# Half tiles turned in mid-projection, value bias added by VectorE, and half a chain pair around the last rotation

## What was changed

The bias matmul that ended each value projection is gone: the bias lies in all 128 rows of `bv_sb`, and VectorE evicts the projection and adds it in one instruction (`stored`, formerly a copy by ScalarE); its place in VectorE's order is written out. For the tiles 4 to 11, the first half is turned at the end of group n + 2 and the second in the middle of the projection of group n + 3; norms and statistics of these tiles come one group earlier. The first half of the first feed-forward pair's first pass stands ahead of the last rotation and its second half behind it; the first group of batches then has only the second pass (16 steps of two matmuls). Loads of the tiles 4 to 7 wait for one key weight less.

```diff
+FIRST_SPLITS = (16, 16, 19, 22, 25, 28, 30, 32)
 def _turns(g):
-    first = {7: [(4, 0), (4, 1)], 8: [(5, 0), (5, 1)], 9: [(6, 0), (6, 1)], 10: [(7, 0), (7, 1)],
-             11: [(8, 0)], 12: [(8, 1), (9, 0)], 13: [(9, 1), (10, 0)], 14: [(10, 1)], 15: [(11, 0), (11, 1)]}
     if g < 16:
-        return first.get(g, [])
+        mid = [(g - 3, 1)] if 7 <= g <= 14 else []
+        end = [(g - 2, 0)] if 6 <= g <= 13 else []
+        return mid, end
     n = 4 * (g // 8 + 1) + g % 8 // 2
-    return [(n, g % 2)] if n < NTILE else []
+    return [], [(n, g % 2)] if n < NTILE else []
...
-        def proj(pi, w, half):
+        def proj(pi, w, half, mid=()):
...
             for dc in range(NDC):
+                if dc == NDC // 2:
+                    for n, part in mid:
+                        transp(n, part)
...
+        def vals(i, mid):
...
-                t.wait_ge(ac_v, i - 1)
+                t.wait_ge(ve_v, i - 1)
             for dc in range(NDC):
+                if dc == NDC // 2:
+                    for n, part in mid:
+                        transp(n, part)
...
-                         start=(dc == 0), stop=False)
-            t.matmul(bank(4 + i % 2), ones_bf[:, :], bv_sb[:, :], start=False, stop=True).then_inc(pe_v, 1)
+                         start=(dc == 0), stop=(dc == NDC - 1))
+            mm.then_inc(pe_v, 1)
...
-        rotate(NPROJ - 1)
...
         t.wait_ge(ac_te, 2 * NTILE)
+        ffn_in(0, 0, NDC // 2)
+        rotate(NPROJ - 1)
+        ffn_in(0, NDC // 2, NDC)
...
                 if e >= 2:
-                    ffn_in(b // VGRP, SPLITS[e - 1], SPLITS[e])
+                    cuts = SPLITS if b > 0 else FIRST_SPLITS
+                    ffn_in(b // VGRP, cuts[e - 1], cuts[e])
... VectorE
+        def stored(i):
+            v.wait_ge(pe_v, i + 1)
+            v.wait_ge(d_bv, 16)
+            dst = kv[:, :].rearrange("q (p e) -> q p e", p=4)[:, :, 4096 + 128 * i:4096 + 128 * (i + 1)]
+            v.tensor_tensor(dst, bank(4 + i % 2).rearrange("q (p e) -> q p e", p=4),
+                            bv_sb[:, :].rearrange("q (p e) -> q p e", p=4), ALU.add).then_inc(ve_v, 1)
         for n in range(4):
             stats(n)
             shift(n)
+        for i in range(4):
+            stored(i)
...
-        for n, i in ((4, 0), (5, 1), (6, 2), (7, 3), (8, -1), (9, -1), (10, 4), (11, 5), (12, 6), (13, -1)):
-            late = n >= 10 or i < 0
-            if late:
+        for n, i in ((4, 0), (5, 1), (6, 2), (7, 3), (8, -1), (9, -1), (10, -1), (11, 4), (12, 5), (-1, 6), (13, -1)):
+            if n >= 0:
                 stats(n)
                 shift(n)
+            if 7 <= n <= 10:
+                stored(n - 3)
             if i >= 0:
                 pi, cs, need, dst = keys(i)
                 rope_cos(pi, cs, need)
                 rope_rest(pi, cs, dst)
-            if not late:
-                stats(n)
-                shift(n)
         for n in range(8, NTILE):
...
+            if pair < 2:
+                stored(4 * tt + 2 * pair)
             if n + 6 < NTILE:
                 stats(n + 6)
+            if pair < 2:
+                stored(4 * tt + 2 * pair + 1)
... ScalarE
         for g in range(8 * NTT):
             tt, k = g // 8, g % 8
-            if k < 4:
-                stored(4 * tt + k)
-            else:
+            mid, end = _turns(g)
+            for n, part in mid:
+                turned(n, part)
+            if k >= 4:
                 evict(4 * tt + k - 4, bk_sb[:, k - 4:k - 3])
-            for n, part in _turns(g):
+            for n, part in end:
                 turned(n, part)
             if g < 16:
-                if 6 <= g < 15:
-                    rstd(g - 2)
-                    norm(g - 2)
+                if 5 <= g <= 13:
+                    rstd(g - 1)
+                    norm(g - 1)
... loads
-            if 4 <= n <= 6:
-                s.wait_ge(d_wk[n - 3], 16)
+            if 4 <= n <= 7:
+                s.wait_ge(d_wk[n - 4], 16)
```

More of the change, by code:

```diff
@@ L246, in build_nc @@
     d_cst = sem("d_cst")
+    d_bv = sem("d_bv")
     d_cf = sem("d_cf")
@@ L260, in build_nc @@
     ac_ln, ac_rs, ac_xn, ac_te = sem("ac_ln"), sem("ac_rs"), sem("ac_xn"), sem("ac_te")
-    ac_ev, ac_sq, ac_v, ac_bl, ac_be = sem("ac_ev"), sem("ac_sq"), sem("ac_v"), sem("ac_bl"), sem("ac_be")
+    ac_ev, ac_sq, ve_v, ac_bl, ac_be = sem("ac_ev"), sem("ac_sq"), sem("ve_v"), sem("ac_bl"), sem("ac_be")
     ac_exp, ac_th = sem("ac_exp"), sem("ac_th")
@@ L308, in tensor_body @@
         t.wait_ge(ve_init, 3)
-        t.wait_ge(d_cst, 16 * 3)
+        t.wait_ge(d_cst, 16 * 2)
         for n in range(4):
@@ L312, in tensor_body, with keys @@
             transp(n, 1)
-        def keys(i):
+        def keys(i, mid):
             tt, s = i // 4, i % 4
@@ L318, in keys @@
                 t.wait_ge(d_wk[s], 16)
-            proj(i, wk_sb[:, 2048 * s:2048 * (s + 1)], tt % 2)
-        def vals(i):
+            proj(i, wk_sb[:, 2048 * s:2048 * (s + 1)], tt % 2, mid)
+        def vals(i, mid):
             tt, s = i // 4, i % 4
@@ L329, in vals @@
                 o = 8192 * (tt % 2) + TW * dc + 128 * s
-                t.matmul(bank(4 + i % 2), xn[:, o:o + 128], wv_sb[:, TW * dc:TW * (dc + 1)],
-                         start=(dc == 0), stop=False)
-            t.matmul(bank(4 + i % 2), ones_bf[:, :], bv_sb[:, :], start=False, stop=True).then_inc(pe_v, 1)
+                mm = t.matmul(bank(4 + i % 2), xn[:, o:o + 128], wv_sb[:, TW * dc:TW * (dc + 1)],
+                         start=(dc == 0), stop=(dc == NDC - 1))
+            mm.then_inc(pe_v, 1)
         for g in range(8 * NTT):
             tt, k = g // 8, g % 8
+            mid, end = _turns(g)
             if k < 4:
-                vals(4 * tt + k)
+                vals(4 * tt + k, mid)
             else:
-                keys(4 * tt + k - 4)
+                keys(4 * tt + k - 4, mid)
             if g >= 16:
-                for n, part in _turns(g):
+                for n, part in end:
                     transp(n, part)
@@ L427, in tensor_body @@
         t.wait_ge(ac_te, 2 * NTILE)
+        ffn_in(0, 0, NDC // 2)
+        rotate(NPROJ - 1)
+        ffn_in(0, NDC // 2, NDC)
         t.wait_ge(ac_sq, NPROJ)
-        t.wait_ge(ac_v, NTILE)
+        t.wait_ge(ve_v, NTILE)
         t.wait_ge(ve_r3, NPROJ)
@@ L842, in gpsimd_body @@
         g.dma_start(out=rot_sb[:, :], in_=dr["rot_t"][:, :]).then_inc(d_cst, 16)
-        g.dma_start(out=bv_sb[:, :], in_=dr["bv_t"][:, :]).then_inc(d_cst, 16)
+        g.dma_start(out=bv_sb[:, :], in_=dr["bv_t"][:, :]).then_inc(d_bv, 16)
         for q in range(4):
@@ L917, in _prep_inputs @@
     bo_t = np.ascontiguousarray(bo.reshape(NQC, 128).T)
-    bv_t = np.zeros((128, 512), f32)
-    bv_t[0, :] = bv
+    bv_t = np.ascontiguousarray(np.broadcast_to(bv, (128, 512)))
     idn = np.eye(128, dtype=f32)
```

## The computation

```python
xn = _layernorm(x)
Q, K, V = xn @ Wq.T + bq, xn @ Wk.T + bk, xn @ Wv.T + bv   # heads split; rope on Q, K
w = softmax(Q @ K.T / sqrt(64))
attn = (w @ V) @ Wo.T + bo
ffn = (silu(xn @ w_gate.T) * (xn @ w_up.T)) @ w_down.T
return x + attn + ffn
```

## Where the time went without the edit

| | us |
|---|---|
| runs, median | 2651.05 |
| runs, lowest and highest | 2485.77, 2960.39 |
| profiled execution | 2486.45 |
| its span (slowest core) | 2484.9 |
| TensorE busy | 2424.4 (98%) |
| VectorE busy | 1534.3 (62%) |
| ScalarE busy | 1446.4 (58%) |

### One profiled run, no edit

The page is one execution under the profiler, slowest core; times in us unless marked ns, Lnnn a source line. Parts: engine busy times, 40 slices in busy tenths (PEclk is TensorE's granted clock), DMA queues, the critical chain, the costliest instruction groups (busy, mean ns, idle before and its releaser), DMA issues.

```text
span 2484.9 us, 49213 instructions; the slowest of 8 cores (2482.7 to 2484.9 us)
## 1 busy us (share of the span) xinstructions
PE 2424.4 (98%) x17696; PEld 1114.1 (45%) x17696; DVE 1534.3 (62%) x1607; ACT 1446.4 (58%) x1508; POOL 133.0 (5%) x255
## 2 busy tenths in 40 slices
PE   5799999999999999999999999999999999999999
PEld 2345544444444444444444444444444444444444
DVE  2566556688888888888888888888888000000000
ACT  3667623588888888888888888888888000000000
POOL 1000000000000000000000000000000000000000
PEclk9899999999999999999999999999999999999999
DMA  9354324223323332332233223323322955555552
GB/s 215 128 148 150 77 52 68 45 42 52 57 51 58 65 63 46 61 52 46 46 65 65 46 46 52 59 46 65 56 46 42 232 128 109 93 112 111 110 110 49
DMA packets 56522, 196.32 MB, mean 79 GB/s; under 512 B 7008, under 2 KB 7136, under 8 KB 52192
## 3 DMA queue, kind: packets, MB, share of 16 engines
q0 software_dynamic: 35120, 126.04, 30.1%
q1 hardware_dynamic: 21168, 67.14, 7.9%
HBM read 298.21 MB, written 16.78 MB: 127 GB/s over the span
## 4 chain that ended last, share of the span: by engine, by line
PE 96%; ACT 1%; issue 1%; DVE 1%; DMA 0%; DVEq 0%; SPq 0%; ACTq 0%
PE ps L419 36%; PE ps L475 22%; PE ps L364 10%; PE ps L379 9%; PE ps L292 8%; PE ps L330 5%; PE ps L386 2%; PE ps L284 1%; PE ps L398 1%; ACT xn L693 1%; PE ps L301 1%; PE ps L306 1%; ACT ptab L763 0%; DVE st_sb L494 0%; DMA xs<-x_n 0%
## 5 line engine op out<-in xcount | busy, mean ns | idle before, releaser
L763 ACT ACTIVATE ptab<-ps,negb_sb 128x1024 bf16<-128x1024 f32 x1024 | 1124.5, 1113 | 223.6 <-PE ps L364 194.5
L419 PE MATMUL ps<-xn,ring 64*128 64x512 bf16 x8192 | 1017.8, 377 | 0.2 <-DVE g_sb L601 0.2
L619 DVE TENSOR_TENSOR acc<-acc,ptab 128x1024 f32<-128x1024 f32 x704 | 861.8, 1224 | 71.2 <-ACT ptab L763 7.5
L419 PEld LDWEIGHTS ps<-xn,ring 64*128 64x128 bf16 x8192 | 422.6, 94 | 463.5 <-issue 54.9
L364 PE MATMUL ps<-qa,kv 64*128 64x512 bf16 x2048 | 394.0, 379 | 5.1 <-ACT ptab L763 2.9
L664 DVE SCALAR_TENSOR_TENSOR out_sb<-ps,bo_sb,xr_sb 128x512 f32<-128x512 f32 x32 | 22.5, 745 | 520.6 <-PE ps L475 520.6
L379 PE MATMUL ps<-ptab,kv 128*64 128x512 bf16 x2048 | 266.8, 382 | 0.3 <-ACT ptab L763 0.3
L475 PE MATMUL ps<-kv,ring 128*128 128x512 bf16 x1024 | 226.4, 379 | 0.0
L364 PEld LDWEIGHTS ps<-qa,kv 64*128 64x128 bf16 x2048 | 109.5, 94 | 197.8 <-issue 113.5
L475 PEld LDWEIGHTS ps<-kv,ring 128*128 128x128 bf16 x1024 | 100.1, 98 | 121.0 <-issue 0.4
L379 PEld LDWEIGHTS ps<-ptab,kv 128*64 128x64 bf16 x2048 | 105.2, 109 | 108.1 <-issue 29.5
(11 more groups left out here) (74 smaller groups left out, 1403.9 us busy)
## 6 DMA issues: line engine op xcount, KB each, us to landing
xs<-x_n SPq DMA_DIRECT2D x32, 1024.0 KB, 6.6
ring<-wg_t POOLq DMA_DIRECT2D x64, 512.0 KB, 7.2
ring<-wu_t POOLq DMA_DIRECT2D x64, 512.0 KB, 9.8
ring<-wd_t POOLq DMA_DIRECT2D x64, 512.0 KB, 6.0
ring<-wq_t POOLq DMA_DIRECT2D x16, 512.0 KB, 6.3
spill<-gst SPq DMA_DIRECT2D x32, 256.0 KB, 9.0
ring<-wo_t POOLq DMA_DIRECT2D x16, 512.0 KB, 8.3
xr_sb<-xr_t SPq DMA_DIRECT2D x16, 512.0 KB, 8.6
```

The source lines that it names most:

```text
L419: mm = t.matmul(bank(6 + up), wslot(wi + up)[r:r + 64, 128 * dc:128 * (dc + 1)], xn[r:r + 64, 8192 * th + TW * dc:8192 * th + TW * (dc + 1 ...
L619: v.tensor_tensor(acc[:, :], before, ptab[:, o:o + 1024], ALU.add).then_inc(ve_ad, 1)
L763: s.activation(ptab[:, o:o + 1024], ps[:, 1024 * u:1024 * (u + 1)], AF.Exp, bias=negb_sb[:, :], scale=0.125).then_inc(ac_exp, 1)
```

## Forecast, written ahead of the run

TensorE, busy for 98% of the span, was taken to set the end. Savings of 6 + 16 + 3.5 = 25 us from 2486 us undisturbed gave 2461 us, range 2448 to 2478 us.

## Measured

The kernel now needs 1.0% less time.

| | before | after |
|---|---|---|
| runs, median us | 2568.41 (4 runs) | 2590.63 (4 runs) |
| runs, lowest us | 2485.39 | 2459.64 |
| profiled execution, us | 2486.45 | 2459.64 |
| its span (slowest core) | 2484.9 | 2458.1 |
| VectorE busy | 1534.3 | 1554.6 |

The ratio of the undisturbed executions is 0.9896, with a 95% interval of 0.9872 to 0.992: 1% faster, about 25.6 us, within 2%. The medians are not to be compared, as in two of the four executions of each kernel one die or both ran at a lower clock (2720.91 and 2797.05 us after the change, where the two others took 2459.64 and 2460.35 us).

A forecast was written before the change was run, and what follows sets the result against it.

The forecast's parts named there:

- the range: Whole kernel: 2448 to 2478 us; within 2% given 0.95, faster by over 2% 0.02, slower by over 2% 0.03.
- The sum: Whole kernel: 6 + 16 + 3.5 = 25 us less, from 2486 us undisturbed to 2461 us.
- three terms: TensorE's stream: bias matmuls removed 6 us, tiles turned by halves 16 us, feed-forward matmuls ahead of the scores 3.5 us.
- The bias: Value projections: all 32 bias matmuls go, VectorE adds while evicting; 28 slots of 0.21 us give 6 us in full.
- the stalled stretch: Third key projection to third token tile's first value projection: TensorE takes 75.4 us, held up by ScalarE.
- The turning: Third key projection to third token tile's first value projection: one half turned in mid-projection, about 59 us, 16 us less.
- the limit of the rounds: Turning of token tiles: ScalarE remains the limit, with eight rounds of 6 us, a little more where a key eviction falls in.
- allowance for one or two slow ones at the start: Turning of token tiles: of eight rounds of 6 us, one or two are slow at the start, within about 59 us.
- some 45 us of matmuls: Third key projection to third token tile's first value projection: matmul work within 75.4 us, with ScalarE holding TensorE up.
- The last rotation: Before the first scores: 32 feed-forward matmuls done ahead, about 1.1 us for ten; saves about 3.5 us.
- The way to slower: VectorE's strict order: stores wait behind statistics and shifts, value projections for their bank; 28 waits of 1.4 us, 2500 us.

## Review

### Why the prediction's sum came out, and its time of 2461 us was not the measured median

The main cause of the measured gain of 25.6 us (undisturbed executions, ratio 0.9896) is the new turning of the tiles 4 to 11: half a tile in mid-projection, with norms and statistics a group earlier. With the old turning put back, its order of norms and statistics and its waits of the loads included, and the rest of the change kept, the kernel took 2473.9 to 2475.0 us instead of 2459.6 and 2460.4, about 14.5 us more. No run parts the turning in mid-projection from the earlier norms. The bias matmuls give 5.5 us (2465.1 to 2465.8 us with them back on TensorE), and half the first feed-forward pair ahead of the batches 3.0 us (2463.0 and 2463.1 us with the last rotation put back). The three make 23.0 of the 25.6 us.

- **The step that failed: the range.** The prediction started from an undisturbed execution of 2486 us, forecast 2461 and gave 2448 to 2478 us as the range of the measured time. The executions of 2459.64 and 2460.35 us lie in it; the median of all four, 2590.63 us, doesn't, as the two others took 2720.91 and 2797.05 us, with a mean granted clock of 0.855 to 0.961 on the cores of one die or both. So the range was one for the kernel's undisturbed time and was given as one for the measured time, though the median before, 2651.05 us, already lay 165 us above the lowest run.
- **The sum.** Forecast 25 us less, measured 25.6 us. The sum held, in part by luck: two of its three terms came out at their size with other parts than the prediction gave them.
- **The bias, forecast 6 us.** The prediction counted a slot of 0.21 us for 28 of the 32 bias matmuls and nothing for the four in the stalled stretch. Putting the matmuls back lengthened the way from the third token tile to the first scores by 4.85 us and the start by 1.36 us, and the stalled stretch by nothing (60.70 against 60.69 us). Right, in size and place. The Trainium skill, "TensorE: Matmul & The Clock Gate", section "Wait — 56ns, not 53.3ns?", gives 215.7 ns from one warm matmul of 512 columns to the next. This trace agrees with 0.22 us (160.33 to 160.55 in the kernel with the bias matmul put back).
- **The turning, forecast 16 us.** The stretch from the third key projection to the third tile's first value projection fell from 75.33 to 60.69 us, 14.6 us; forecast were 59 us. A second step of the prediction failed here, the limit of the rounds. Its round, from one tile's first half to the next tile's, of 6 us and set by ScalarE, is right for the later tiles (5.9 us) and wrong for the first four (6.8 to 7.3 us): there VectorE works off the statistics of one tile, the shift, which waits for ScalarE, and the rotation of a key projection, one behind the other. Shown by shortening the statistics alone (a quarter of the columns for four tiles): those rounds fell to 5.9 to 6.1 us and the stretch to 56.74 us. The four rounds lie 3.8 us above four times 6; the forecast's allowance for one or two slow ones at the start, about 4 us by its sum, covered that by luck.
- **VectorE's order.** The Trainium skill, "PSUM — Partial Sum Buffer", section "Engine vs sequencer instructions", says that VectorE's queue is a strict FIFO. The trace agrees: VectorE stood still for 1.03 us until ScalarE's reciprocal deviation came (71.60 us), and the rotation behind that in its order began only then (71.84), though ScalarE had written its input at 60.42 us.
- **What the prediction left out: the clock in the turning stretch.** It put all of the stretch above some 45 us of matmuls down to ScalarE's pace. Before the change the granted clock was 0.83 to 0.91 of full speed between 60 and 140 us, so a part of that time was spent at the lower level (1.2 GHz instead of 2.4). Three projections in the stretch took 5.14 to 5.23 us from their start to the next instruction instead of 3.45, 5.2 us together. On the slowest cores the stretch fell by 14.7 us (75.43 to 60.70), and three things make 14.3 of them: TensorE's listed idle time went from 22.3 to 14.1 us, those 5.2 us went, and so did 0.9 us of bias matmuls. A fourth slow projection stood just behind the stretch, where the way to the first scores lost 1.5 us on top of the bias. The forecast of the stretch contained the clock without naming it, because the new rounds were built from ScalarE's durations; the 1.5 us behind it were in no term.
- **What a lower clock costs after the change.** On the slowest core the granted clock was 1.00 in all of the stretch. On the cores 0 and 7 it fell behind a pause of 2.80 us (0.71 and 0.65 from 90 to 94 us), and yet their stretches took 60.75 and 60.81 us against 60.62 to 60.72 on the others: the slow matmuls ran in time that TensorE would have waited (12.7 us of idle time instead of 14.1). No run parts the clock from the pauses in the old order.
- **The clock and the pauses.** The Trainium skill, "TensorE: Matmul & The Clock Gate", section "What's actually happening", says that the array's clock is throttled when idle and that activity releases it. The trace agrees so far: the slow projections, 5.30 to 5.45 us long, all stand behind waits for ScalarE's copy; but two others behind the same waits of 1.35 us ran at full speed (3.61 us).
- **The last rotation, forecast 3.5 us.** The prediction counted 32 matmuls ahead of the batches in full, at about 1.1 us for ten. The first group of scores fell from 16.83 to 13.32 us in the mean of the cores, 3.5 us, but not by that alone. Before, two blocks of ten matmuls in it ran at the lower clock, and the rounds with them took about 2.5 us each instead of 1.30, so some 2.4 us of the 16.8 were the clock's and 14.4 us would be left (an estimate from these rows). After, the group took 12.7 us on the three cores at full clock and 13.5 to 13.8 on the other five. So the work moved ahead is worth about 1.7 us, as ScalarE's exponentials set a round of 1.00 us where ten matmuls and the scores took 1.30; the other 1.8 us are time at the lower clock. The size was right by luck. The first scores still wait for VectorE, and the group follows the exponentials, as forecast.
- **The way to slower, met in one place.** Value projections were to wait for stores that stand behind other work in VectorE's order. The trace shows no such wait: VectorE waits for the projection ahead of 24 of the 32 stores, and TensorE's waits don't name the store. But in one of the rounds that VectorE sets, a store of 0.69 us made the round 7.3 us instead of 6.8.

What stays open: some 0.9 us in the rest of the kernel, and a part of the 1.67 us at the start. The first tile's four bias matmuls make 0.86 us of those; the start alone differs by 0.5 us between three kernels without them (55.97, 56.26 and 56.52 us, against 57.64 and 57.33 us in the two with them).

### What to carry to other kernels

Cost a matmul that only adds a bias by its slot in the stream, and take it out where the evicting engine has room; where TensorE waits anyway, it gives nothing. Where a stage moves work between three engines, write the round of each engine by itself, waits for the others included, tile by tile: the longest one sets the pace, and it can change from one tile to the next. Where pauses of an engine are to go, read from the rows whether its work beside them ran at the lower clock, and give that a term of its own: a forecast of the right size can hide it. For a time that is measured with its disturbances, forecast the undisturbed time and say apart what the median may be.

### What the runs showed of the hardware

Pauses of 1.3 to 1.4 us on either side of a half turn, again and again, went along with projections at the lower clock in the kernel before and with the old turning put back (granted 0.83 to 0.91), though not each time. After the change, pauses of 1.2 to 2.8 us between a projection and the next half turn left the clock at 1.00 on the slowest core; on two of the eight cores it fell for about 3 us behind the pause of 2.8 us. In the first group of scores a pause of 2.15 us, the same on all cores after the change, left three cores at full clock and five not, which took 0.8 to 1.1 us longer for the group. Where TensorE had idle time left, as in the turning stretch, the lower clock cost nothing that the times show.

A line of windows of the changed kernel (window, length, busy us and instructions by engine, granted clock, DMA share, GB/s) and one of the kernel with the old turning put back:

```profile
80.00:100.00 20.00, 13.52 (x96) 7.18 (x96) 13.88 (x27) 14.23 (x17) 1.08 (x2) 1.00 0.58 185
```

```profile
80.00:100.00 20.00, 14.53 (x87) 7.36 (x88) 12.76 (x24) 11.49 (x12) 1.09 (x2) 0.91 0.50 136
```

TensorE is busy for less of this window after the change (13.52 us against 14.53), and yet at the full clock: a part of the other kernel's busy time is the slow projection itself.

VectorE's statistics of 128 columns instead of 512 took 0.86 instead of 2.46 us for four: 0.40 us less for 384 columns fewer in each.
